# The third bf16 part of the attention's queries and keys made on VectorE instead of GpSimd

### What is the reference?

```python
q, k, v = proj(Wq, bq), proj(Wk, bk), proj(Wv, bv)      # (B, H, 500, 16)
K_sample = k[:, :, samp_idx, :]
QKs = jnp.einsum('bhle,bhse->bhls', q, K_sample) * scale
M = QKs.max(-1) - QKs.mean(-1)
U = jnp.argmax(M, axis=-1)
q_red = jnp.take_along_axis(q, U[:, :, None, None], axis=2)
...
```

### Which lines change?

The subtractions of all batches are issued by VectorE. Those of batch 1 stand before the first maximum. For batches 2 to 7, the first subtraction of batch b + 2 stands after the twelfth maximum of batch b, and the second after the second maximum of the batch that follows. GpSimd keeps its gathers and additions in the same order.

```diff
--- before.py
+++ after.py
@@ -711,15 +711,6 @@
                                           ).then_inc(S(q + f"row_ld{tau % RING}"), 16)
                 pool.wait_ge(S(q + "results_in"), 1)
 
-                def first_rest(b):
-                    pool.wait_ge(S("part1_ready"), b + 1)
-                    gp.tensor_tensor(out=qk_rest, in0=qk_rest, in1=parts[:, :, 0, :], op=ALU.subtract).then_inc(S("rest_ready"), 1)
-
-                def second_rest(b):
-                    pool.wait_ge(S("part2_ready"), b + 1)
-                    pool.wait_ge(S("rest_ready"), b + 1)
-                    gp.tensor_tensor(out=parts[:, :, 2, :], in0=qk_rest, in1=parts[:, :, 1, :], op=ALU.subtract).then_inc(S("parts_ready"), 1)
-
                 def gather(n):
                     b, i = n // (J * c.K), n % (J * c.K)
                     k, t = (i // J, J * b + i % J) if f == 0 else (i % c.K, J * b + i // c.K)
@@ -742,24 +733,11 @@
                 if f == 0:
                     for n in range(32):
                         gather(n)
-                        if n >= 24 and n % 8 == 3:
-                            first_rest(n // 8 - 2)
-                        if n >= 24 and n % 8 == 5:
-                            second_rest(n // 8 - 2)
                     for b in range(3, B):
                         add(b, 0)
                         add(b, 1)
-                        more = range(8 * b + 8, 8 * b + 16) if b + 1 < B else ()
-                        for n in more[0:2]:
+                        for n in range(8 * b + 8, min(8 * b + 16, 8 * B)):
                             gather(n)
-                        first_rest(b - 1)
-                        for n in more[2:3]:
-                            gather(n)
-                        second_rest(b - 1)
-                        for n in more[3:]:
-                            gather(n)
-                    first_rest(B - 1)
-                    second_rest(B - 1)
                 else:
                     for n in range(NT * c.K):
                         gather(n)
@@ -1073,19 +1051,27 @@
                                            ALU.mult, ALU.add).then_inc(S(q + "combined"), 1)
                 dve.wait_ge(S(q + "combined"), c.K * J * (b + 1))
 
+            def first_rest(b):
+                dve.wait_ge(S("part1_ready"), b + 1)
+                TT(out=qk_rest, in0=qk_rest, in1=parts[:, :, 0, :], op=ALU.subtract).then_inc(S("rest_ready"), 1)
+
+            def second_rest(b):
+                dve.wait_ge(S("part2_ready"), b + 1)
+                dve.wait_ge(S("rest_ready"), b + 1)
+                TT(out=parts[:, :, 2, :], in0=qk_rest, in1=parts[:, :, 1, :], op=ALU.subtract).then_inc(S("parts_ready"), 1)
+
             def attention(me, dve):
 
                 for b in range(3):
                     combine(FFN[0], b)
                     variance(h, b, b + 1)
                     if b == 1:
-                        dve.wait_ge(S("part1_ready"), 1)
-                        TT(out=qk_rest, in0=qk_rest, in1=parts[:, :, 0, :], op=ALU.subtract).then_inc(S("rest_ready"), 1)
-                        dve.wait_ge(S("part2_ready"), 1)
-                        dve.wait_ge(S("rest_ready"), 1)
-                        TT(out=parts[:, :, 2, :], in0=qk_rest, in1=parts[:, :, 1, :], op=ALU.subtract).then_inc(S("parts_ready"), 1)
+                        first_rest(0)
+                        second_rest(0)
                     if b < 2:
                         scales(13 + b, b, b + 1)
+                first_rest(1)
+                second_rest(1)
                 for b in range(B):
                     for g, (j, lo, hi) in enumerate(GROUPS):
                         n = len(GROUPS) * b + g
@@ -1098,6 +1084,10 @@
                                 variance(h, b + 2, b + 3)
                             if g == 2:
                                 scales(15 + b, b + 2, b + 3)
+                            if g == 11:
+                                first_rest(b + 2)
+                        if g == 1 and 0 < b < B - 1:
+                            second_rest(b + 1)
                 wait_bank(dve, "MT")
                 emptied(v.tensor_copy(mrow, bank(at["MT", 0])[0:64, 0:L]))
                 dve.wait_ge(S("emptied_dve"), nth[at["MT", 0]])
```

### What did one profiled run look like?

One profiled execution on the slowest core, in us unless ns is written; L12 is line 12 of the kernel. 1 busy time (PEld: TensorE's weight loads), 2 busy tenths in 40 slices (PEclk: granted clock), 3 DMA queues, 4 the chain that ended last, 5 costly groups with the idle time before them and its releaser, 6 DMA issues.

```text
span 1267.9 us, 18789 instructions
## 1 busy us (share of the span) xinstructions
PE 779.4 (61%) x4781; PEld 616.3 (49%) x4782; DVE 766.9 (60%) x2219; ACT 416.4 (33%) x1127; POOL 599.8 (47%) x619
## 2 busy tenths in 40 slices
PE   0106963979999267788677601569999997541000
PEld 0105453779999134344255500358888886431000
DVE  6994275746666348878741599956666665533332
ACT  2354151614444324333001500844445453210000
POOL 8862000355552636652100000567777775377776
PEclk9657975569999556656556565569999999855555
DMA  2390069012222295686400120414344459522222
GB/s 68 119 375 1 1 187 349 3 39 68 68 73 52 58 157 96 119 125 95 73 1 0 44 83 5 132 45 105 102 102 105 106 89 74 65 61 69 61 69 60
DMA packets 116910, 111.06 MB, mean 88 GB/s; under 512 B 16779, under 2 KB 103690, under 8 KB 116618
## 3 DMA queue, kind: packets, MB, share of 16 engines
q1 hardware_dynamic: 101252, 78.56, 24.3%
q0 software_dynamic: 15616, 32.01, 13.8%
HBM read 81.03 MB, written 29.46 MB: 87 GB/s over the span
## 4 chain that ended last, share of the span: by engine, by line
PE 44%; DVE 26%; DMA 9%; POOL 9%; issue 5%; ACT 4%; SPq 2%; DVEq 0%; POOLq 0%; ACTq 0%
PE ps L512 12%; PE ps L506 11%; POOL zbuf L730 7%; DVE zbuf L1093 5%; DMA zbuf<-xrows,holder 3%; DVE bnst L778 3%; DVE zbuf L1002 3%; DMA zbuf<-results,place 3%; PE ps L1568 3%; PE ps L502 2%; PE ps L1678 2%; PE ps L1596 2%; DMA big<-parts 2%; PE ps L1719 2%; ACT xbuf L1371 2%
## 5 line engine op out<-in xcount | busy, mean ns | idle before, releaser
L709 POOL DMA_INDIRECT zbuf<-xrows,holder x264 | 254.5, 964 | 140.4 <-PE ps L502 87.6
L730 POOL DMA_INDIRECT zbuf<-results,place x192 | 185.7, 967 | 90.1 <-issue 51.1
L512 PE MATMUL ps<-big,zbuf 128*128 x1328 | 205.4, 287 | 19.7 <-ACT zbuf L474 11.4
L506 PE MATMUL ps<-zbuf,tbuf 128*128 128x128 f32 x1340 | 203.0, 284 | 2.0 <-DVE zbuf L433 2.0
L512 PEld LDWEIGHTS ps<-big,zbuf 128*128 128x128 f32 x1328 | 170.9, 194 | 30.6 <-issue 28.4
L506 PEld LDWEIGHTS ps<-zbuf,tbuf 128*128 128x128 f32 x1340 | 174.4, 196 | 5.8 <-DVE zbuf L433 1.7
L1093 DVE TENSOR_REDUCE zbuf<-ps 125x3 f32<-125x1500 f32 (+1 forms) x96 | 143.2, 1540 | 45.7 <-PE ps L1568 45.0
L474 ACT ACTIVATE zbuf<-ps,tbuf 128x128 f32<-128x128 f32 x335 | 115.0, 365 | 154.0 <-PE ps L506 153.4
L433 DVE COPY zbuf<-ps 128x128 f32<-128x128 f32 x264 | 76.9, 291 | 139.0 <-PE ps L506 134.9
L1568 PE MATMUL ps<-big 97*125 97x500 bf16 x256 | 110.4, 575 | 51.0 <-DVE zbuf L1093 31.1
L1072 DVE SCALAR_TENSOR_TENSOR h<-zbuf,gate,h 125x128 f32<-125x128 f32 x152 | 52.8, 352 | 123.6 <-DMA zbuf<-results,place 121.8
(11 more groups left out here) (355 smaller groups left out, 1163.5 us busy)
## 6 DMA issues: line engine op xcount, KB each, us to landing
results<-zbuf SPq DMA_DIRECT2D x130, 128.0 KB, 1.8
big<-kappa SPq DMA_DIRECT2D x8, 1750.0 KB, 20.8
big<-parts SPq DMA_DIRECT2D x96, 125.0 KB, 6.2
big<-in_L_ffn_W_dram SPq DMA_DIRECT2D x10, 1024.0 KB, 9.1
big<-in_L_ffn_W_dram SPq DMA_DIRECT2D x64, 128.0 KB, 2.7
parts<-zbuf SPq DMA_DIRECT2D x8, 750.0 KB, 4.5
zbuf<-xrows,holder POOLq DMA_INDIRECT x264, 2.6
xrows<-xbuf SPq DMA_DIRECT2D x2, 1792.0 KB
```

Source lines behind the costliest of these rows:

```text
L506: last = t.matmul(ps[:, (2 if k < c.HC // 2 else 4) + u % 2, 128 * k:128 * k + 128], ring.w1[u % U][:, 128 * k:128 * k + 128], ring.rT[u % ...
L512: last = t.matmul(ps[:, 6 + u % 2, 0:D], ring.hid[u % 2][:, 128 * k:128 * k + 128], w2v[:, bass.ds(e, 1), k, :].rearrange("p e d -> p (e d ...
L709: gp.indirect_dma_start(ring.rows[tau % RING], None, xrows[:, :], bass.IndirectOffsetOnAxis(ap=holder[:, tau:tau + 1], axis=0)).then_inc(S ...
L730: gp.indirect_dma_start(got[n % 8], None, results[f][:, :], bass.IndirectOffsetOnAxis(ap=place[f][:, k, t:t + 1], axis=0)).then_inc(S(f"go ...
```

### How long did it take before?

| what | value |
| --- | --- |
| kernel, median of 3 runs | 1270.65 us (1268.3 to 1271.75) |
| the profiled execution's own time | 1269.81 us |
| its span in the profile | 1267.9 us |
| TensorE matmul busy | 779.4 us (61%) |
| VectorE busy | 766.9 us (60%) |
| GpSimd busy | 599.8 us (47%) |
| ScalarE busy | 416.4 us (33%) |
| maxima on VectorE, L1093 | 96, 143.2 us busy, 1540 ns each |
| granted TensorE clock, mean | 0.716 of full speed |

### What did the forecast say?

VectorE was taken to bound the score loop: six pairs add 14.8 us, less 1.3 us hidden in batch 6 and 2.4 us of batch 4's load wait, about +11 us, giving 1281.7 us, range 1276 to 1287.

### Faster or slower?

Slower: a run takes 0.69% more time than it did.

| | before | after |
| --- | --- | --- |
| kernel, median | 1270.86 us (1268.3 to 1272.44, 5 runs) | 1278.62 us (1277.97 to 1281.97, 5 runs) |
| ratio after / before | | 1.0069, 95% interval 1.0049 to 1.0090 |
| profiled execution, span | 1267.9 us | 1276.9 us |
| VectorE busy | 766.9 us | 783.1 us |
| GpSimd busy | 599.8 us | 572.4 us |

The score loop alone became 10.2 us longer. It begins 1.9 us later, and the rest of the kernel behind it is 3.1 us shorter in this profile (1276.9 - 658.74 = 618.2 us against 1267.9 - 646.60 = 621.3 us). That stretch is the same code in all kernels of this study, and it took from 618.2 to 625.2 us over their eight profiles.

What follows compares the result with a forecast made beforehand.

Steps and rivals of the forecast that it cites:

- VectorE sets the pace of the score loop: Attention's score loop: VectorE's maxima set a middle batch's period of 22.96 us; the new subtractions will hardly fill its mid-batch gaps.
- The price of a pair: Between VectorE's maxima in the score loop: a pair costs 2.46 us, so six pairs add 14.8 us.
- That the longer maxima would cover batch 4's load wait: Before batch 4 in the score loop: the longer maxima phase can cover the 2.39 us wait on loads, taking off 2.4 us.
- That the subtraction inside batch 6 is hidden: Batch 6 of the score loop: batch 7's store and loads already make it wait, so 1.26 us is hidden.
- The sum: Over the score loop: 14.8 - 1.3 - 2.4 = 11.1, so about +11 us, which reaches the kernel's end.
- That the pair for batch 1 is free: Before the score loop's first maxima: batch 1's pair falls into VectorE's wait there and costs nothing.
- The rival, that GpSimd's relief would bring the stacks: Score loop: GpSimd freed of 29 us, stacks earlier, load waits nearly halved, subtractions in VectorE's gaps; about 1266 us, chance 0.05.

### Why was the prediction right, and where its terms were off?

**The main cause.** The kernel became 0.7% slower because VectorE sets the pace of the score loop, and each pair of subtractions put between its maxima adds 2.2 us to a batch: the period of an undisturbed middle batch rose from 22.96 to 25.15 us. When six such pairs, with results that nobody uses, were added to the kernel before, at a place where GpSimd mostly did no subtraction, and all its real work was left where it was, it took 1278.84 us, ratio 1.0069 to the kernel before, the same as the changed kernel's. When the same number of operations was put into VectorE's gaps of 1.65 and 1.37 us in mid batch, it took 1270.81 us, ratio 1.0014 (0.9992 to 1.0035), no measurable difference. So it is VectorE's time at these places, not its total, as the prediction had said. (It took the period of 22.96 us between the starts of two equal rows and called them ends; the difference is the same.)

**The price of a pair: mis-sized.** The prediction took 1.20 + 1.26 us from the rows and 6 x 2.46 = 14.8 us for the six pairs. Measured, the next maximum starts 1.11 us after each subtraction, 2.2 us a pair and 13.3 us in all. The row of an instruction ends after the next one has begun. The Trainium skill, "Perfetto Trace Analysis", section "Optimizing Scalar/DVE Operations", says that a part of an instruction's profiled time, the wait for its write's acknowledgement, overlaps with the next instruction; the trace agrees, with rows of 1.19 us that start 1.11 us ahead of the next one.

**That the longer maxima would cover batch 4's load wait: this step failed.** Before batch 4, TensorE had waited 2.39 us for the loads of its operands, and the prediction gave back the whole of it. In the changed kernel TensorE waited 2.61 us there, and VectorE still idled 1.49 us, where it had idled 2.37 us. The prediction treated the chain of the parts (second subtraction, store, twelve loads, scores) as fixed, but the second subtraction now comes after the second maximum of the batch ahead, so the store starts 5.9 us into that batch, and scores follow 18 us after the store, 19.3 us for batch 4. This is a second limit, at nearly the same height as VectorE's own work, and above it at batch 4: there the period was 26.76 us. With the first subtraction back on GpSimd, VectorE had 1.1 us less work a batch, and yet the kernel took 1280.19 us (ratio 1.0093) and its loop was only 3.0 us shorter; its period was 24.76 us, set by that chain, where VectorE's work alone would have allowed 24.05. The chain alone does not hold the changed kernel either: with the second subtraction moved ahead to just after the first maximum, nearly all load waits vanished, the one before batch 4 among them, while the period stayed at 25.17 us, and the kernel took 1277.0 us (ratio 1.0071). Its loop was 190.1 us against 194.1, so the late second subtraction has a share of 4 us in the loop's 10.2 us, nearly all of it before batches 4 and 7; the kernel's time does not resolve it. Only with the second subtraction on GpSimd, which lowers both limits, did the period drop to 24.07 us and the kernel to 1272.98 us (ratio 1.0027).

**That the subtraction inside batch 6 is hidden: right.** The prediction took the chain of batch 7, its store and loads, to set that time, whatever VectorE did in batch 6. Batch 7's first maximum came 23.9 us after batch 6's, after 24.2 us before, and VectorE's idle time before it fell from 5.3 to 4.05 us, about the 1.1 us of that subtraction.

**The sum.** The prediction had 14.8 - 1.3 - 2.4 = 11 us. The loop grew by 10.2 us: 13.3 us for the pairs, less 1.3 us in batch 6, 1.3 us of idle time used up before batches 3 (0.4 us) and 4 (0.9 us), and 0.4 us by which a mid-batch gap of VectorE in batch 4 was shorter (0.98 instead of 1.37 us, for a reason that was not traced); that comes to 10.3 us. That the forecast of 11 us lies so near is in part luck: the pairs were put 1.5 us too high, the wait before batch 4 was given back 1.5 us too freely, and the two cancel. The kernel's median grew by 7.8 us, the ratio's interval is 6 to 11 us. The stretch behind the loop, the same code in all eight profiles, spread over 7 us, so these runs do not resolve the difference between 7.8 and 10.2 us.

**That the pair for batch 1 is free: true for VectorE, open for the transfers.** VectorE was idle there. But its store now starts 2.0 us earlier, at 457.28 instead of 459.24 us, while batch 0's loads are still under way; from the store of batch 0 to the first maximum it took 21.4 us instead of 20.5, and 21.1 to 22.2 us in the three other kernels that kept this pair on VectorE. But one kernel with this pair on GpSimd, and so the later store, had 21.4 us too, and no run isolated this.

**The rival, that GpSimd's relief would bring the stacks (the loaded operands of a batch) earlier and make the kernel faster.** It did not happen. GpSimd's 27 us went into idle time, and the stores started later in a batch than before (5.9 us behind the first maximum instead of about 4.2), since the second subtraction had to queue behind VectorE's maxima.

### What carries over to other kernels?

Before work is moved to the engine that sets the pace, look where in its period it has gaps, and put the work there: the same twelve operations cost about 9 us at one place and nothing measurable at another. Price an added instruction by the distance between starts, not by the length of its row. And when a producer is moved behind other work in the queue of the pacing engine, compute the period of the loop through its consumer as well: here that second limit lay within 0.4 us of the first, so that taking 1.1 us a batch off VectorE alone gained 3.0 us in the loop and nothing that the kernel's time shows.

### What did the runs show of the hardware?

A VectorE subtraction of 128 x 1000 elements with both inputs in SBUF takes 1.19 us, but waits out a GpSimd subtraction that started earlier: 2.81 us beside one that began 0.3 us before it, with its end 1.05 us behind the other's. When extra pairs at the changed kernel's places ran beside GpSimd's own subtractions, VectorE's twelve operations averaged 1.73 us, and the period rose to 25.45 to 26.80 us; with the pairs that mostly stood clear the operations averaged 1.33 us, and the period was 24.99 to 25.55 us. The kernels took 1281.53 us (ratio 1.0103, interval 1.0069 to 1.0137) and 1278.84 us (1.0069, 1.0047 to 1.0090); the kernel's time alone does not separate them. The changed kernel is spared this: GpSimd subtracts nothing there, and VectorE's subtractions in its loop take 1.19 us. It goes the other way too: where an extra operation of VectorE started during the first of two additions of GpSimd and so ran ahead of the second, that pair of additions took 3.45 us instead of 2.67. The Trainium skill, "SBUF — State Buffer", section "Who interferes with whom", describes this as a lock on the read side that goes to whoever comes first, for VectorE instructions with two SBUF inputs and GpSimd instructions that read SBUF; by that rule the later operation ends about one run length after the earlier one, and the trace agrees (1.05 us, where two such operations in a row start 1.11 us apart).
